# Bias of half the tanh groups on VectorE, and the scans' diagonal sets on ScalarE

**Trace summary.** How to read it: one execution, slowest core, us unless ns; L and a number is a source line. 1 busy time by engine, 2 the same in 40 slices (tenths; PEclk the granted TensorE clock), 3 DMA queues, 4 the chain that set the end, 5 groups by cost and what they waited for, 6 DMA issues and landing times. The chain is left out here.

```text
span 18314.5 us, 706197 instructions
## 1 busy us (share of the span) xinstructions
PE 14934.4 (82%) x316868; PEld 8018.6 (44%) x316868; DVE 12320.7 (67%) x13376; ACT 13849.4 (76%) x23399; POOL 11188.3 (61%) x5861
## 2 busy tenths in 40 slices
PE   8888988777888898777888898877788888877777
PEld 4554554223554455323455455422355445532333
DVE  8997998103998899411899799810399889941133
ACT  5775887996775788799577688799677578879933
POOL 7995998001996999300699599800299699930000
PEclk9999999888999999988999999988899999998877
DMA  1121222000221222000112122200022122200033
GB/s 54 61 63 50 72 73 59 1 1 24 62 62 47 70 73 73 23 1 1 56 61 62 50 73 73 59 1 1 25 62 62 47 70 73 73 23 1 1 120 125
DMA packets 490166, 908.52 MB, mean 50 GB/s; under 512 B 87345, under 2 KB 94145, under 8 KB 483537
## 3 DMA queue, kind: packets, MB, share of 16 engines
q1 hardware_dynamic: 487120, 863.20, 15.7%
HBM read 656.29 MB, written 38.80 MB: 38 GB/s over the span
## 5 line engine op out<-in xcount | busy, mean ns | idle before, releaser
L711 POOL TENSOR_TENSOR arena<-xT,arena 128x1024 f32<-128x1024 f32 x4096 | 9804.8, 2534 | 95.6 <-DVE xT L609 88.7
L609 DVE TENSOR_TENSOR_SCAN xT<-arena,ps 128x512 f32<-128x512 f32 x7168 | 8615.7, 1264 | 262.2 <-ACT arena L529 76.8
L529 ACT ACTIVATE arena<-arena,na 128x512 f32<-128x512 f32 x8192 | 5780.3, 718 | 2405.1 <-DVE xT L609 2308.3
L383 PEld LDWEIGHTS ps<-arena 64*64 64x64 f32 x262144 | 4372.7, 138 | 3962.0 <-DVE xT L609 2423.3
L383 PE MATMUL ps<-arena 64*64 64x64 f32 x262144 | 4944.7, 225 | 1074.0 <-DVE xT L609 992.3
L405 PE MATMUL ps<-arena,pair 128*64 128x512 f32 x16384 | 4339.0, 627 | 237.3 <-POOL arena L711 232.3
L1209 ACT ACTIVATE arena<-V,arena 128x1536 f32<-128x1536 f32 (+42 forms) x3072 | 4099.9, 1428 | 82.2 <-PE ps L1171 81.4
L1171 PE MATMUL ps<-arena,w2pick 128*32 128x512 f32 (+3 forms) x18432 | 2362.7, 655 | 1216.6 <-ACT arena L1199 746.3
L1234 DVE COPY arena<-ps 128x512 f32<-128x512 f32 (+2 forms) x576 | 356.6, 644 | 3603.8 <-PE ps L1147 3603.8
L1259 POOL TENSOR_SCALAR_AFFINE_SELECT arena<-arena 128x128 f32<-128x128 f32 x128 | 37.4, 292 | 4479.6 <-ACT arena L1199 4479.6
L1171 PEld LDWEIGHTS ps<-arena,w2pick 128*32 128x32 f32 x18432 | 585.4, 123 | 2797.1 <-issue 1213.5
(11 more groups left out here) (220 smaller groups left out, 10065.6 us busy)
## 6 DMA issues: line engine op xcount, KB each, us to landing
arena<-c_rows_dram SPq DMA_DIRECT2D x4096, 128.0 KB, 2.9
arena<-arena SPq DMA_DIRECT2D x640, 256.0 KB
arena<-in_u_dram SPq DMA_DIRECT2D x64, 1024.0 KB, 7.4
residual_dram<-xT SPq DMA_DIRECT2D x10, 2048.0 KB, 6.3
xT<-residual_dram SPq DMA_DIRECT2D x48, 256.0 KB, 5.0
xT<-in_xT_dram SPq DMA_DIRECT2D x4, 2048.0 KB, 8.4
xT<-in_xT_dram SPq DMA_DIRECT2D x32, 256.0 KB, 4.8
xT<-residual_dram SPq DMA_DIRECT2D x4, 2048.0 KB, 7.7
```

The source lines that it names most:

```text
L383: m = e.matmul(b[HP * x:HP * x + HP, u, at:at + HP], duT[HP * r:HP * r + HP, it % 2, j, g * HP:g * HP + HP], D[HP * r:HP * r + HP, 2 * q + ...
L529: e.activation(decay[:, j % NA, :], turned(d) if st.turn_b else d, ACT.Exp, scale=w["na"][:, st.kw, g, q:q + 1]).then_inc(a_ready, 1)
L609: e.tensor_tensor_scan(H[:, 2 * (i % NHS) + h, :], decay[:, j % NA, :], b_pair(i)[:, h, :], first, ALU.mult, ALU.add).then_inc(scan_done, 1)
L711: e.tensor_tensor(G[:, 2 * (i % NGS):2 * (i % NGS) + 2, :], H[:, 2 * (i % NHS):2 * (i % NHS) + 2, :], c.to_broadcast([P, 2, T]), ALU.mult) ...
```

**Starting point.**

- time, median of 3: 18330.21 us (18327.27 to 18349.21)
- profiled execution: own time / span: 18316.22 / 18314.5 us
- TensorE busy: 14934.4 us, 82%
- ScalarE busy: 13849.4 us, 76%
- VectorE busy: 12320.7 us, 67%
- GpSimd busy: 11188.3 us, 61%
- GpSimd weighing states, L711: 9804.8 us, 4096 instructions
- VectorE scans, L609: 8615.7 and 1232.7 us, 8192 instructions
- ScalarE tanh, L1209: 4099.9 us, 3072 instructions
- granted TensorE clock, mean: 0.93

**Computes.**

```python
# both scan layers: four directions, 256 channels, 16 states, 4096 positions
delta = jax.nn.softplus(delta + delta_bias[None, :, None])
def step(h, inp):
    u_i, d_i, b_i, c_i = inp
    dA = jnp.exp(d_i[..., None] * A)
    h = h * dA + (d_i * u_i)[..., None] * b_i[:, None, :]
    y = jnp.einsum('gdn,gn->gd', h, c_i)
    return (h, y)
...
# attention: 16 features, 4096 tokens of one image, strictly causal
t = jnp.tanh(f[:, :, None, :] + g[:, None, :, :] + b1)
scores = jnp.einsum('bija,a->bij', t, w2[:, 0]) + b2[0]
e = jnp.exp(scores) * flag
w = e / (jnp.sum(e, axis=-1, keepdims=True) + 1e-10)
return jnp.einsum('bij,bjh->bih', w, x)
```

**Change tried.** In attention the groups 1 and 3 of a pass no longer carry the bias in the tanh call: VectorE adds it into a buffer, one pass ahead, and one in-place tanh covers the four slices over the full width of the pass. Groups 0 and 2 stay as they were and share one buffer. In the second scans GpSimd makes two of the 16 diagonal sets of a step instead of six. The product du is stored in the order of time, and TensorE's turn takes the blocks of 64 where it needs them. The bias of delta becomes a row of ones in the matmul, two calls of ScalarE take the place of four, and VectorE keeps the last states of two pairs by one instruction.

```diff
 def by_pool(ly, p, n):
-    return n % 2 == 1 if p == 0 else ly == 1 and n in (0, 1, 9, 13, 14, 15)
+    return n % 2 == 1 if p == 0 else ly == 1 and n in (0, 15)
...
 def turn_du(s, st, prepped):
...
     for j in range(4):
         for h in range(2):
-            m = e.transpose(ps[:, M0 + j // 2, (j % 2) * 2 * P + h * P:(j % 2) * 2 * P + h * P + P],
-                            du[:, h, j * P:j * P + P], ident[:, :])
+            for r in range(2):
+                at = 2 * P * r + HP * j
+                m = e.matmul(ps[HP * r:HP * r + HP, M0 + j // 2, (j % 2) * 2 * P + h * P:(j % 2) * 2 * P + h * P + P],
+                             du[:, h, at:at + HP], ident[:, :], start=True, stop=True)
...
-def abs_relu(s, ly, st, h):
+def abs_relu(s, st):
...
-    raw = ps[:, M0:M0 + 2, T // 2 * h:T // 2 * h + T // 2]
-    e.activation(tmp[:, h, :].rearrange("p (r t) -> p r t", r=2), raw, ACT.Abs, bias=bias)
-    e.activation(delta[:, p % 2, h, :].rearrange("p (r t) -> p r t", r=2), raw, ACT.Relu, bias=bias).then_inc(ar_done, 1)
+    raw = ps[:, M0:M0 + 2, :].rearrange("p r (h t) -> p h r t", h=2)
+    e.activation(tmp[:, :, :].rearrange("p h (r t) -> p h r t", r=2), raw, ACT.Abs)
+    e.activation(delta[:, p % 2].rearrange("p h (r t) -> p h r t", r=2), raw, ACT.Relu).then_inc(ar_done, 1)
...
 def keep_state(s, ly, st, n):
-    if st.last or ly == 0:
+    if st.last or ly == 0 or n % 2 == 0:
...
-    e.tensor_reduce(carry[:, 0, 2 * n:2 * n + 2], H[:, x:x + 2, T - 1:T],
+    e.tensor_reduce(carry[:, 0, 2 * n - 2:2 * n + 2], H[:, x:x + 4, T - 1:T],
...
 # GpSimd's du: two halves, written in blocks of 64 -> one product in the order of time
-    for h in range(2):
-        u = order(ly, st.k % 2, st.nat, h)
-        d = delta[:, st.p % 2, h, :]
-        o = blocks(du[:, h, :])
...
+    d, o = delta[:, st.p % 2], du[:, :, :]
...
+        i = e.tensor_tensor(o, d, u, ALU.mult)
+    i.then_inc(du_done, 1)
...
 # ScalarE, attention
     for a in passes:
         for u in range(4):
-            since(e, sc_mm, 4 * a.index + u - 1)
-            for c in range(4):
-                n, f = a.width(u, c), A16 * a.blk + 4 * c + u
-                e.activation(tanh[(4 * u + c) % NT][:, 0:n], a_g[:, a.off:a.off + n], ACT.Tanh,
-                             bias=f_bias[:, f:f + 1]).then_inc(th_done, 1)
+            if u % 2:
+                e.wait_ge(summed, 8 * a.index + 4 * (u // 2) + 4)
+                t = tanh[u][:, :, 0:a.N]
+                i = e.activation(t, t, ACT.Tanh)
+            else:
+                since(e, sc_mm, 4 * a.index + u - 1)
+                for c in range(4):
+                    n, f = a.width(u, c), A16 * a.blk + 4 * c + u
+                    i = e.activation(tanh[u][:, c, 0:n], a_g[:, a.off:a.off + n], ACT.Tanh, bias=f_bias[:, f:f + 1])
+            i.then_inc(th_done, 1)
...
 # VectorE, attention
+    def add_bias(a, u):
+        since(e, sc_mm, 4 * (a.index - 1) + u + 1)
+        for c in range(4):
+            f = A16 * a.blk + 4 * c + u
+            e.tensor_scalar(tanh[u][:, c, 0:a.N], a_g[:, a.off:a.off + a.N], f_bias[:, f:f + 1], None, ALU.add).then_inc(summed, 1)
...
     for a in passes:
+        nx = passes[a.index + 1] if a.index + 1 < len(passes) else None
+        if nx:
+            add_bias(nx, 1)
+            add_bias(nx, 3)
         for x, z, n in a.banks:
```

More of the change, by code:

```diff
@@ L27 @@
 ROWS = T // W
-XR = 40
+XR = 41
 HP = P // 2
@@ L66, in program @@
         group_mean = sb("group_mean", [P, P])
+        one_row = sb("one_row", [P, 1])
         mean256 = sb("mean256", [P, 1])
@@ L76, in program @@
                 wx=sb(f"wx{n}", [P, kk, 2, XR]), wdt=sb(f"wdt{n}", [CR + XR, kk, DI]),
-                dtb=sb(f"dtb{n}", [P, kk, 2]), na=sb(f"na{n}", [P, kk, NGR, NQ]),
+                na=sb(f"na{n}", [P, kk, NGR, NQ]),
                 dd=sb(f"dd{n}", [P, kk, 2]), dsum=sb(f"dsum{n}", [P, 2, 2]),
@@ L83, in program @@
         xT = sb("xT", [P, L])
-        V = sb("V", [P, 2, L])
-        ypad = sb("ypad", [P, 2, PW * PW])
+        VY = sb("VY", [P, 2 * L + 2 * PW * PW])
+        V = VY[:, 0:2 * L].rearrange("p (h t) -> p h t", h=2)
+        ypad = VY[:, 2 * L:2 * L + 2 * PW * PW].rearrange("p (d x) -> p d x", d=2)
         Y = ypad[:, :, 0:L]
@@ L135, in program, with four @@
         rden = sb("rden", [P, 2])
-        a_xn, a_g = V[:, 0, :], V[:, 1, :]
-        tok = ypad[:, 0, 0:32 * (P + 1)].rearrange("p (j d) -> p j d", j=32)
-        tanh = [region("D", PASS, i * PASS) for i in range(8)]
+        a_g, a_xn = V[:, 0, :], V[:, 1, :]
+        tok = VY[:, 2 * L + 2 * PW * PW - 32 * (P + 1):].rearrange("p (j d) -> p j d", j=32)
+        assert L + 4 * PASS <= 2 * PW * PW + L + L - 32 * (P + 1)
+        def four(v):
+            return v.rearrange("p (c n) -> p c n", c=4)
+        own_bias = four(arena[:, 0:4 * PASS])
+        added = [four(arena[:, 4 * PASS:8 * PASS]), four(VY[:, L:L + 4 * PASS])]
+        tanh = [own_bias, added[0], own_bias, added[1]]
         scores = whole("duT")
@@ L215, in program @@
         cleared = attn_sem("tanh_buffers_cleared")
+        summed = attn_sem("bias_added")
         th_done, sc_mm = attn_sem("tanh_done"), attn_sem("tanh_group_read")
@@ L304, in built_count @@
             return sum(1 for x in range(p * NS + n + 1) if by_pool(ly, x // NS, x % NS) == own)
-        def blocks(v):
-            return v.rearrange("p (j r t) -> p j r t", r=2, j=4)
         def b_pair(i):
@@ L337, in turn_b @@
                 e = s.e
-                e.wait_ge(ar_done, 2 * st.p + 2)
+                e.wait_ge(ar_done, st.p + 1)
                 for j in range(4):
@@ L355, in turn_du @@
                 e = s.e
-                e.wait_ge(du_done, 2 * st.it + 2)
+                e.wait_ge(du_done, st.it + 1)
                 e.wait_ge(delta_done, prepped)
@@ L454, in copy_rows @@
                     e.wait_ge(c_sent, 32 * p)
-                e.activation(cr[0:CR + XR, :], ps[0:CR + XR, M0, 0:T // 2], ACT.Copy).then_inc(cr_done, 1)
+                e.activation(cr[0:CR + XR, :], ps[0:CR + XR, M0, 0:T // 2], ACT.Identity, bias=one_row[0:CR + XR, :]).then_inc(cr_done, 1)
             def copy_b(s, st):
@@ L470, in diagonal @@
                 i.then_inc(d_act, 1)
-            def abs_relu(s, ly, st, h):
+            def abs_relu(s, st):
                 e, p = s.e, st.p
-                bias = lay[ly]["dtb"][:, st.kw, h:h + 1]
                 e.wait_ge(dt_done, p + 1)
-                if h == 0 and p:
+                if p:
                     e.wait_ge(delta_done, p)
-                if h == 0 and p >= 2:
+                if p >= 2:
                     e.wait_ge(rep_done, 64 * (p - 1))
-                raw = ps[:, M0:M0 + 2, T // 2 * h:T // 2 * h + T // 2]
-                e.activation(tmp[:, h, :].rearrange("p (r t) -> p r t", r=2), raw, ACT.Abs, bias=bias)
-                e.activation(delta[:, p % 2, h, :].rearrange("p (r t) -> p r t", r=2), raw, ACT.Relu, bias=bias).then_inc(ar_done, 1)
+                raw = ps[:, M0:M0 + 2, :].rearrange("p r (h t) -> p h r t", h=2)
+                e.activation(tmp[:, :, :].rearrange("p h (r t) -> p h r t", r=2), raw, ACT.Abs)
+                e.activation(delta[:, p % 2].rearrange("p h (r t) -> p h r t", r=2), raw, ACT.Relu).then_inc(ar_done, 1)
             def exp(s, st):
                 e, p = s.e, st.p
-                e.wait_ge(ar_done, 2 * p + 2)
+                e.wait_ge(ar_done, p + 1)
                 e.activation(tmp[:, :, :], tmp[:, :, :], ACT.Exp, scale=-1.0).then_inc(ex_done, 1)
@@ L534, in run @@
                 s.copy_rows(its[0])
-                s.abs_relu(ly, its[0], 0)
-                s.abs_relu(ly, its[0], 1)
+                s.abs_relu(its[0])
                 s.copy_b(its[0])
@@ L549, in run @@
                     s.copy_rows(its[1])
-                    s.abs_relu(ly, its[1], 0)
                 for st in its:
@@ L563, in run @@
                         if late and n == 0:
-                            s.abs_relu(ly, late, 1)
+                            s.abs_relu(late)
                         if late and n == 1:
@@ L575, in run @@
                             s.copy_rows(prep)
-                        if prep and n == 15:
-                            s.abs_relu(ly, prep, 0)
                         made = built(ly, its, st, n)
@@ L614, in saved @@
                 it, n = i // NS, i % NS
-                return sum(NS for x in s.its[:it] if not x.last) + (0 if s.its[it].last else n + 1)
+                return sum(s.kept for x in s.its[:it] if not x.last) + (0 if s.its[it].last else (n + 1 if s.kept == NS else n // 2 + 1))
             def keep_state(s, ly, st, n):
                 e, i = s.e, st.it * NS + n
-                if st.last or ly == 0:
+                if st.last or ly == 0 or n % 2 == 0:
                     return
                 e.wait_ge(scan_done, 2 * i + 2)
-                x = 2 * (i % NHS)
-                e.tensor_reduce(carry[:, 0, 2 * n:2 * n + 2], H[:, x:x + 2, T - 1:T],
```

(79 more changed lines are left out.)

**Effect.** Run time went down by 1.7%.

The changed kernel took 18027.1 us (median of three runs, 18021.57 to 18041.46) against 18330.21 us; the ratio is 0.9833 with a 95% interval of 0.9811 to 0.9856. It is 303 us faster where 400 us were forecast; the forecast was 17930 us.

The account below looks back on a forecast made before the run. Bounds: VectorE in the first scans, GpSimd in the second, ScalarE in attention. Savings of 10, 190 and 200 us sum to 400 us off 18330, giving 17930 us, range 17760 to 18130.

Parts of the forecast that it names:

- mostly in slack: Scans: TensorE's turn of du, 16 matmuls instead of 8 transposes, estimated 1 to 2 us more a step, mostly hidden.
- strongest way to a slower kernel: Scans: longer turn delays inputs, ScalarE's copies delay decays, 2.5 us in 256 steps, 640 us; 18770 us; slower 0.06.
- The first scans were to lose 10 us: First layer's scans: GpSimd loses about 0.4 us a step, VectorE stays the bound; about 10 us off.
- The second scans were to lose 190 us: Second layer's scans: moving four diagonal sets and shortening du products cuts 45.7 to 44.2 us a step, 128 steps.
- Attention was to lose 200 us: Attention: merged tanh saves 288 us, extra columns cost about 40 us, TensorE's wait grows; 200 us left.
- a call costs 0.25 us beside its columns: Attention, ScalarE: fixed cost of a call, taken from a 64-column copy of 0.26 us; 6 calls saved in 192 passes.
- the causal cut that was given up: Attention: merged tanh calls also run over columns that the causal cut had saved, costing about 40 us.
- VectorE was to have room for the additions: Attention: VectorE, busy 50 of 500 us, can take the bias additions.
- TensorE's wait was to grow: Attention: TensorE's groups come earlier against ScalarE, so its wait, 16 us in 800, grows.

**Why the prediction was right in direction and 97 us too low.**

**The main cause of the outcome.** The profiled executions are 289 us apart (the medians 303 us), and the stages tell where. Attention's tanh stage lost 181 us and the second scans lost 168 us, both because work left the engine that bound the stage. The first scans grew by 72 us, because TensorE's turn of du became longer; the rest of the span lost 13 us. The turn cost the second scans as well. With du and its turn put back to the old form and everything else changed, the kernel took 17921.6 us; with only GpSimd's part put back and the longer turn kept, it took 18037.9 us. The longer turn alone costs 116 us there, more than the whole miss of 97 us.

**The step that failed: the longer turn lies "mostly in slack".** The prediction put 1 to 2 us more a step on TensorE and nothing of it into the sum; only its strongest way to a slower kernel had the turn hold up the scans' inputs. The turn went from 8 transposes of one instruction each, 1.09 us, to 16 matmuls of two instructions each, 1.97 us: 0.88 us more, less than supposed, but in 256 steps that is 225 us, and about half came out at the end, 116 us or 0.45 us a step. What the prediction had for slack were shares: TensorE was busy 444 of 500 us in the first scans, 89%, less than VectorE and GpSimd. But around the turn it has none. It may write the inputs of a pair only once VectorE has scanned the pair before the last, since there are two PSUM buffers, and in that part of a step it runs inputs, turn, inputs, two sums and inputs again without a gap. With the short turn it had 0.16 us to spare before the next inputs, and VectorE ran 20 scans on end across the turn; with the long one VectorE's scans waited 0.26 us behind the turn and 0.25 us once more two pairs later. With the short turn and GpSimd's old product back, VectorE's idle time before the scans fell from 24.7 to 12.4 us in 800 us of the first scans; before the change it was 12.8 us.

**The first scans were to lose 10 us through GpSimd's shorter product.** No such gain was seen: with the old product and the long turn, the first scans took 5264.6 us against 5264.0 us with the new one. The term was mis-sized too, at 0.4 us a step: the product went from 56.2 us busy to 52.7 us in 20 steps, 0.18 us a step. VectorE was to be the bound there, and then relief of GpSimd could not count by the prediction's own reading; whether it would with a short turn, no run tells.

**The second scans were to lose 190 us.** They lost 168 us, and 213 us with the old turn put back (5871.6 to 5658.3 us). The mechanism was the one foretold: with four of the six sets back on GpSimd the stage rose by 149 us and GpSimd was busy 500 of 500 us again. ScalarE took the sets, 409 to 455 of 500 us, without becoming the bound. But the sum is not settled in its parts. The sets' 149 us less the 51 us that the longer turn costs in this stage (5709.2 against 5658.3 us, with GpSimd's old product in both) leave 98 of the 168 us; the other 70 us lie with the rest of the change there, such as VectorE's state copies, which went from 32.1 to 17.0 us in 800 us, or the parts don't simply add. No run took these out by themselves. That 168 us is near 190 us owes something to luck, since a cost that was left out and gains that were not priced offset each other.

**Attention was to lose 200 us.** It lost 181 us, but by another mechanism than "a call costs 0.25 us beside its columns", so this nearness was luck. A call that is merged away saves 0.09 us. The prediction took its 0.25 us from a copy of 64 columns that occupies ScalarE 0.26 us; that copy reads a scale per partition, and 64 columns, at the 0.86 ns of the merged call (5.31 us for 6144), are an estimated 0.06 us of it. As much again as from merging came from something that the prediction didn't price: a call without a bias operand is 0.09 to 0.10 us shorter, and eight in a pass lost theirs. Three runs build the sum up. With the additions on VectorE, full widths and four calls with a bias operand of zeros, the stage took 4481.7 us, 50 us more than before. That fits the causal cut that was given up, forecast at 40 us: the traces have 4259840 columns of tanh after and 4202496 before, and the 57344 more are an estimated 50 us at 0.86 ns. Without the operand the stage took 4352.6 us, 129 us less. With one call for four it took 4250.3 us, 102 us less. The Trainium skill, page ScalarE: Activation LUTs, section What ACT_TABLE_LOAD costs, states that a call with immediate scale and bias takes 186 ns beside its columns and that calls back to back overlap by about 93 ns, so a call that is saved would be worth an estimated 93 ns; the measured 0.09 us agrees. With the two measured prices in the sum, 6 x 0.09 + 8 x 0.09 = 1.26 us in 192 passes, less 40 us, would have given 202 us.

**VectorE was to have room for the additions, and TensorE's wait was to grow.** Both held. VectorE went from 50 to 208 of 500 us. An addition over 1536 columns lasts 1.012 us on average and one over 2048 columns 1.280 us, so each further column takes 0.52 ns. The Trainium skill, page VectorE: DVE Perf Modes, section Mode 2×_2P — use both read ports for one tensor, states two results a cycle for such an operation, float32 with one tensor and both ends in SBUF, which at the 0.96 GHz of its section Specifications would be an estimated 0.52 ns a column; the trace agrees. ScalarE's wait ahead of the tanh grew from 20.8 to 26.8 us in the first image, nearly all of it for TensorE, and its wait ahead of the exponential shrank from 5.0 to 0.9 us between 3300 and 4100 us.

**What to carry to other kernels.**

Before work is put on an engine that "has slack", look at the timeline at the very place where it goes: an engine at 89% can be the one that everybody waits for in a part of each step, and the test is how long it waits before its next instruction there (0.16 us here), not its share. Count the instructions too: a float32 transpose of 128 columns was one instruction on TensorE, and the same block as two matmuls against the identity was four, for 1.8 times the time. On ScalarE price a call in three parts, columns, call and operands: dropping a per-partition bias was worth as much as dropping a call, 0.09 us each.

**What the runs showed of the hardware that was not expected.**

A bias operand per partition costs ScalarE 0.09 us a call even when it holds zeros: 5.96 us against 5.59 us for four calls of 1536 columns, 136 us in the whole kernel.

GpSimd's mean durations were no price while it was the bound. Before, in 2100 to 2900 us of the second scans, a weighing of states lasted 2.81 us on average and a diagonal set 1.10 us. Sixteen weighings of 2.81 us alone would fill 45.0 of the 45.9 us of a step, with six sets and two products still to come: the durations overlapped, as 280 weighings of 2.81 us are 788 us in 711.7 us of busy time. After the change they lasted 2.41 and 0.68 us. The number of sets is not all of that: with the six sets put back and everything else changed, GpSimd was again busy all the time, and yet they lasted 2.50 and 0.76 us. What made them longest before stays open. What a set cost is better read from the stage, 149 us for 4 sets in 128 steps, 0.29 us each at the end.
